# Expert blocks filled by gathers from one-hot matmuls instead of a scatter and a reload

### What is the reference?

```python
rc = gelu(conv1d_same(xt, rc_w1, rc_b1)); rc = conv1d_same(rc, rc_w2, rc_b2)
logits = transpose(rc).reshape(-1, E)                 # E = 10
vals, idx = top_k(logits, 2); gv = softmax(vals)
gates = zeros((N, E)).at[arange(N)[:, None], idx].set(gv)
h = elu(einsum('nd,edh->enh', x2, e_w1) + e_b1)       # d = 128, h = 512
eo = einsum('enh,ehd->end', h, e_w2) + e_b2
y = einsum('end,ne->nd', eo, gates)
sh = conv1d_same(silu(conv1d_same(xt, sh_w1, sh_b1)), sh_w2, sh_b2)
z = x + y + sh
return layernorm(z) * ln_g + ln_b                     # added to the residual stream
```

### What does the change do?

The kernel writes the token rows in token order to DRAM by one plain transfer (row 0 is zero). VectorE builds from each pair's slot a one-hot of its block (times the pair's row number, in two parts that bf16 holds exactly) and a one-hot of its place in the block; fourteen matmuls multiply them and give, per slot, the row number. GpSimd gathers each block by these numbers, twelve ahead of the loop and eleven inside it, each behind a result scatter. Result buffers go from four to eight. The transposes of the first two blocks move into the last chunk of the shared convolution, the first upward product ahead of the residual; the gate transposes move into blocks 3 to 9; the last tanh moves behind the third block's exponential; VectorE's last two shared products move behind the blocks. The expert list of the weight loads is computed later on VectorE.

```diff
-LOADS = [(0, 2), (2, 6), (6, 14), (14, NB)]
+LOADS = [(0, 2), (2, 6), (6, 12), (12, 16), (16, 20), (20, NB)]
+AHEAD = 12
-NU, NEB, NTT, NY = 4, 4, 3, 4
+NU, NEB, NTT, NY = 4, 4, 3, 8
...
 # SyncE
-            sp.dma_start(xs_fill[:, :, 0:D], zero_s[:]...broadcast_to([P, NB, D])).then_inc(S("xs_zero"), 16)
-            sp.dma_start(xs_fill[:, :, D:XW], spare_id[:]).then_inc(S("xs_zero"), 16)
+            sp.dma_start(x_dram[0:1, 0:D], zero_s[0:1, :]).then_inc(S("x_rows"), 16)
+            sp.wait_ge(S("x3_copied"), 1)
+            sp.wait_ge(S("gk_done"), 2)
+            sp.dma_start(x_dram[1:, :].rearrange("(k p i) d -> p k (i d)", k=TOP, i=NT), x3e.rearrange("p k i d -> p k (i d)"))\
+                .then_inc(S("x_rows"), 16)
             sp.wait_ge(S("own_done"), 1)
             for j in range(EARLY):
                 load_weights(j)
-            sp.wait_ge(S("scattered"), 16 * TOP * NT)
-            for k, (a, b) in enumerate(LOADS):
-                sp.dma_start(xb[:, a:b, :], xs_dram[a * P:b * P, :].rearrange("(j p) d -> p j d", p=P)).then_inc(S(f"ld_xb{k}"), 16)
...
 # GpSimd
-            pool.wait_ge(S("slot_done"), 1)
-            for n in range(TOP * NT):
-                pool.indirect_dma_start(xs_dram, bass.IndirectOffsetOnAxis(ap=slot[:, n:n + 1], axis=0), x3e[:, n // NT, n % NT, :], None)\
-                    .then_inc(S("scattered"), 16)
+            def gather(j):
+                k = [a <= j < b for a, b in LOADS].index(True)
+                pool.indirect_dma_start(xb[:, j, :], None, x_dram, bass.IndirectOffsetOnAxis(ap=ids[:, j:j + 1], axis=0))\
+                    .then_inc(S(f"ld_xb{k}"), 16)
+            pool.wait_ge(S("x_rows"), 16 * 3)
+            pool.wait_ge(S("ids_done"), 1)
+            for j in range(AHEAD):
+                gather(j)
+            for j in range(NB - 1):
+                pool.wait_ge(S("yb_done"), j + 1)
+                pool.indirect_dma_start(ys_dram, bass.IndirectOffsetOnAxis(ap=y_ids[:, j:j + 1], axis=0), yb[:, j % NY, :], None)\
+                    .then_inc(S(f"ys_out{j % NY}"), 16)
+                if AHEAD + j < NB:
+                    gather(AHEAD + j)
...
 # TensorE
+            def slot_ids(k):
+                pe.wait_ge(S("c1_done"), 2)
+                pe.wait_ge(S("in_row_done"), k + 1)
+                for n in range(k * NT, (k + 1) * NT):
+                    ins = mm(ps[ID_BANK][:, 0:2 * NB], in_row[:, n, :], id_cols[:, n].rearrange("p s j -> p (s j)"),
+                             start=(n == 0), stop=(n == TOP * NT - 1))
+                ins.then_inc(S("ids_mm"), 1)
+            slot_ids(0)
             for c in range(2, HC):
...
-                    if c == 2 and m == 2:
-                        gate_transposes()
+                    if c == 2 and m == 1:
+                        slot_ids(1)
+                    if c == 3 and m == 0:
+                        block_x(0)
+                        block_x(1)
...
+            block_up(0)
             residual(Z_BANKS[0], x3, TILES[0])
             shared_down(0, 0)
-            block_x(0)
-            block_x(1)
             residual(Z_BANKS[1], x3, TILES[1])
-            block_up(0)
...
 # VectorE
+            link(V.tensor_tensor(reached[:], by_slot(slot[:], NB - 1), to_slots(iota[:, IOTA_R:IOTA_R + NB - 1], NB - 1), ALU.is_ge))
+            link(V.tensor_reduce(slot_blk[:], reached[:], AX.X, ALU.add))
+            link(V.scalar_tensor_tensor(slot_row[:], slot_blk[:], -float(P), slot[:], ALU.mult, ALU.add))
+            link(V.tensor_tensor(in_blk[:], by_slot(slot_blk[:], NB), to_slots(iota[:, IOTA_B:IOTA_B + NB], NB), ALU.is_equal))
+            V.tensor_tensor(id_cols[:], in_blk[:]...broadcast_to([P, TOP * NT, 2, NB]), parts_id, ALU.mult)
+            for k in range(TOP):
+                sl = slice(k * NT, (k + 1) * NT)
+                V.scalar_tensor_tensor(in_row[:, sl, :], slot_row[:, sl]...broadcast_to([P, NT, P]),
+                                       float(NT), rows_s[:, R_PLACE:R_PLACE + 1, :].broadcast_to([P, NT, P]),
+                                       ALU.mult, ALU.is_equal).then_inc(S("in_row_done"), 1)
...
             shared_sums(0)
+            owners()
             for c in range(HC - 2):
                 shared(c)
                 shared_sums(c + 1)
+                if c == 0:
+                    gates_of()
+                    y_places()
             shared_sums(HC - 1)
-            shared(HC - 2)
-            shared(HC - 1)
...
                 if step < NB:
                     block_x(step)
                 block_elu(step - 2)
+            shared(HC - 2)
+            shared(HC - 1)
```

More of the change, by code:

```diff
@@ L65 @@
 C_ID = C_ZERO + 1
-C_HALF = C_ID + 2 * NT
+C_HALF = C_ID + 4 * NT
 C_N = C_HALF + 1
-XW, X_ID, X_GATE = D + 2, D, D + 1
+XW, X_GATE = D + 1, D
 R_TOK, R_GAMMA, R_RC2, R_LNG, R_LNB, R_IOTA, R_PLACE = range(7)
 R_N = 7
-IOTA_E, IOTA_P, IOTA_B, IOTA_T = 0, 16, 32, 64
+IOTA_E, IOTA_P, IOTA_B, IOTA_T, IOTA_R, IOTA_S = 0, 16, 32, 55, 62, 84
 FAR = 100.0
@@ L103 @@
 M_BANK = [{1: 0, 2: 1, 0: 2, 3: 3}, {1: 4, 2: 6, 0: 7, 3: 5}]
-G_BANK = (4, 3)
+G_COL, G_STEP = 2 * P, 3
 PAIRS = {1: (0, NP), 0: (1, NP), 2: (0, NP - 1)}
@@ L119, in conv_pieces, with build @@
     return out
-def build(nc, xT, wtok, wqkvo, wrc1, wrc2, wsh1, wsh2, wexp, b2sh, cols, rows, brow, ident, tri, upper, spare_ids, out):
+def build(nc, xT, wtok, wqkvo, wrc1, wrc2, wsh1, wsh2, wexp, b2sh, cols, rows, brow, ident, upper, out):
     with ExitStack() as ctx:
@@ L215, in build @@
         xb = sb("xb", [P, NB, XW])
-        xid = sb("xid", [P, NB], I32)
+        ids = sb("ids", [P, NB], I32)
+        y_ids = sb("y_ids", [P, NB], I32)
+        ids_f = sb("ids_f", [P, NB])
+        spare_of = sb("spare_of", [P, NB])
         xTb = sb("xTb", [P, 2, P])
@@ L236, in build @@
         nblk = sb("nblk", [P, E])
-        ahead = sb("ahead", [P, E, E])
         bst = sb("bst", [P, E])
@@ L241, in build @@
         placed = sb("placed", [P, TOP, NT, E])
-        slot_f = sb("slot_f", [P, TOP * NT])
-        slot = sb("slot", [P, TOP * NT], I32)
+        slot = sb("slot", [P, TOP * NT])
         past = sb("past", [1, NB, E])
@@ L253, in build @@
         gates = sb("gates", [P, NT, E + 1])
-        xs_dram = nc.dram_tensor("xs_rows", (NB * P, XW), F32, kind="Internal").ap()
-        ys_dram = nc.dram_tensor("ys_rows", ((TOP * N + NB * P), D), F32, kind="Internal").ap()
+        reached = sb("reached", [P, TOP * NT, NB - 1])
+        slot_blk = sb("slot_blk", [P, TOP * NT])
+        slot_row = sb("slot_row", [P, TOP * NT])
+        in_blk = sb("in_blk", [P, TOP * NT, NB])
+        in_row = sb("in_row", [P, TOP * NT, P], BF16)
+        id_cols = sb("id_cols", [P, TOP * NT, 2, NB], BF16)
+        both = sb("both", [P, NT + 1, E], BF16)
+        x_dram = nc.dram_tensor("x_rows", (1 + TOP * N, XW), F32, kind="Internal").ap()
+        ys_dram = nc.dram_tensor("ys_rows", (1 + TOP * N + NB, D), F32, kind="Internal").ap()
         psum = ctx.enter_context(nc.psum_tensor("psum", [P, 8, 512], F32))
@@ L380, in _ @@
             sp.dma_start(rows_s[:, R_TOK + 1:, :], rows[:, R_TOK + 1:, :]).then_inc(S("ld_cst"), 16)
-            for dst, src in ((cols_s, cols), (tri_s, tri), (upper_s, upper)):
+            for dst, src in ((cols_s, cols), (upper_s, upper)):
                 sp.dma_start(dst[:], src).then_inc(S("ld_cst"), 16)
@@ L492, in _ @@
             pool.tensor_tensor(wu12_l[:, 0], wu12[:, 0], wu_h[:, 1], ALU.subtract).then_inc(S("wu1_l"), 1)
[L493 to L496, removed]
-            pool.wait_ge(S("slot_done"), 1)
-            for n in range(TOP * NT):
-                pool.indirect_dma_start(xs_dram, bass.IndirectOffsetOnAxis(ap=slot[:, n:n + 1], axis=0), x3e[:, n // NT, n % NT, :], None)\
-                    .then_inc(S("scattered"), 16)
[L501 to L510, removed]
+            def gather(j):
[6 more added lines that the diff above has]
+                gather(j)
+            pool.wait_ge(S("ys_zero"), 16)
+            pool.wait_ge(S("y_ids_done"), 1)
+            for j in range(NB - 1):
[4 more added lines that the diff above has]
+                    gather(AHEAD + j)
             for done, k in enumerate((1, 0)):
@@ L646, in _ @@
             contexts(0)
-            pe.wait_ge(S("sub1"), 1)
+            pe.wait_ge(S("sub_done"), 2)
             contexts(3)
@@ L652, in residual @@
                 mm(ps[bank][:, 0:len(tiles) * D], ident_s[:], src[:, tiles[0]:tiles[-1] + 1, :], start=True, stop=False)
-            pe.wait_ge(S("sub2"), 1)
-            pe.wait_ge(S("inv3"), 1)
+            pe.wait_ge(S("sub_done"), 3)
+            pe.wait_ge(S("inv_done"), 4)
             def context_transposes(k):
@@ L724, in block_x @@
                     if j == a:
-                        pe.wait_ge(S(f"ld_xb{k}"), 16)
+                        pe.wait_ge(S(f"ld_xb{k}"), 16 * (LOADS[k][1] - a))
                 if j < 2:
@@ L729, in block_x @@
                     pe.wait_ge(S("xTb_done"), j - 1)
+                i = j - G_STEP
```

(117 more changed lines are left out.)

32 lines of the change are left out of this document (9 added, 23 removed).

### What does the profiler show before the change?

The page is one execution under the profiler, slowest core; times in us unless marked ns, Lnnn a source line. Parts: engine busy times, 40 slices in busy tenths (PEclk is TensorE's granted clock), DMA queues, the critical chain, the costliest instruction groups (busy, mean ns, idle before and its releaser), DMA issues.

```text
span 160.1 us, 3076 instructions
## 1 busy us (share of the span) xinstructions
PE 151.9 (95%) x1015; PEld 134.4 (84%) x1015; DVE 129.0 (81%) x349; ACT 78.2 (49%) x195; POOL 87.0 (54%) x77
## 2 busy tenths in 40 slices
PE   7999899999999999999999999999999999999970
PEld 2598689899985658889899987999999999989830
DVE  0069999979998999879977766999999999893591
ACT  2322947201035779952034314677777777741040
POOL 1073799999999684001777720056464454542050
PEclk9999999999999999999999999999999999999999
DMA  5899999985960000000199119999999995101604
GB/s 151 274 411 410 268 197 278 215 100 98 184 111 2 0 0 6 0 0 0 50 247 373 60 49 274 374 395 377 310 336 274 323 313 188 34 33 30 219 0 115
DMA packets 19697, 28.35 MB, mean 177 GB/s; under 512 B 4982, under 2 KB 14337, under 8 KB 19682
## 3 DMA queue, kind: packets, MB, share of 16 engines
q1 hardware_dynamic: 17062, 21.47, 43.8%
q0 software_dynamic: 1696, 5.52, 14.4%
q10 hardware_dynamic: 924, 1.17, 2.7%
HBM read 19.73 MB, written 5.28 MB: 156 GB/s over the span
## 4 chain that ended last, share of the span: by engine, by line
PE 65%; DVE 11%; POOL 9%; DMA 6%; issue 4%; ACT 1%; DVEq 0%; POOLq 0%
PE psum L756 13%; PE psum L627 13%; PE psum L744 12%; POOL xs_rows L499 8%; PE psum L558 5%; PE psum L535 4%; DMA xT_s<-xT 3%; PE psum L716 3%; PE psum L858 3%; PE psum L552 2%; DVE stats L1145 2%; PE psum L731 2%; DVE raw L1290 1%; DMA xs_rows<-xT_s,slot 1%; DMA xb<-xs_rows 1%
## 5 line engine op out<-in xcount | busy, mean ns | idle before, releaser
L509 POOL DMA_INDIRECT ys_rows<-yb,xid x22 | 21.5, 977 | 25.9 <-ACT yb L1102 18.2
L1092 ACT ACTIVATE wu<-psum,wring 128x128 f32<-128x128 f32 x92 | 26.0, 371 | 9.5 <-PE psum L744 9.5
L1412 DVE SCALAR_TENSOR_TENSOR tb<-psum,wring,wu 128x128 f32<-128x128 f32 x92 | 25.9, 344 | 0.8
L756 PE MATMUL psum<-wring,tb 128*128 128x128 f32 x184 | 24.8, 278 | 0.1
L744 PE MATMUL psum<-xTb,wring 128*128 128x128 f32 x184 | 24.3, 275 | 0.0
L499 POOL DMA_INDIRECT xs_rows<-xT_s,slot x14 | 14.1, 1009 | 17.5 <-DVE slot L1343 13.6
L756 PEld LDWEIGHTS psum<-wring,tb 128*128 128x128 f32 x184 | 22.3, 191 | 0.6 <-DVE tb L1412 0.3
L744 PEld LDWEIGHTS psum<-xTb,wring 128*128 128x128 f32 x184 | 22.4, 192 | 0.5 <-issue 0.5
L627 PE MATMUL psum<-prod,ident_s 128*128 128x196 f32 (+1 forms) x120 | 21.6, 341 | 0.0
L627 PEld LDWEIGHTS psum<-prod,ident_s 128*128 128x128 f32 x120 | 21.1, 190 | 0.0
L360 POOL TENSOR_TENSOR prod<-es,vt 128x3136 f32<-128x3136 f32 x3 | 19.3, 6522 | 0.0
(11 more groups left out here) (183 smaller groups left out, 276.5 us busy)
## 6 DMA issues: line engine op xcount, KB each, us to landing
wring<-wexp SPq DMA_DIRECT2D x23, 514.0 KB, 4.9
wu<-raw POOLq DMA_DIRECT2D x2, 1536.0 KB, 11.8
raw<-wsh SPq DMA_DIRECT2D x2, 768.0 KB, 8.6
xs_rows<-zero_s SPq DMA_DIRECT2D x1, 1472.0 KB, 16.2
ys_rows<-zero_s SPq DMA_DIRECT2D x1, 896.0 KB, 17.5
xT_s<-xT SPq DMA_DIRECT2D x2, 384.0 KB, 6.0
wu<-wsh SPq DMA_DIRECT2D x1, 768.0 KB, 6.6
xb<-xs_rows SPq DMA_DIRECT2D x1, 585.0 KB, 6.0
```

The lines of the kernel that those rows point to most:

```text
L509: pool.indirect_dma_start(ys_dram, bass.IndirectOffsetOnAxis(ap=xid[:, j:j + 1], axis=0), yb[:, j % NY, :], None)\
L756: ins = mm(ps[Y_BANK][:, 0:D], tb[:, j % NTT, c, :], wring[:, j % NR, W2 + c * P:W2 + (c + 1) * P], start=(c == 0), stop=(c == HC - 1))
L1092: ins = A(eb[:, j % NEB, c, :], ps[U_BANKS[j % NU]][:, c * P:(c + 1) * P], ACT.Exp, bias=wring[:, j % NR, B1 + c:B1 + c + 1])
L1412: ins = V.scalar_tensor_tensor(tb[:, j % NTT, c, :], ps[U_BANKS[j % NU]][:, c * P:(c + 1) * P], wring[:, j % NR, B1 + c:B1 + c + 1], eb[:, ...
```

### What were the times without the change?

| | us |
|---|---|
| median of three runs | 162.38 (162.07 to 162.84) |
| time of the profiled execution | 161.94 |
| span of the profiled execution | 160.1 |
| TensorE busy (matmul) | 151.9, 95% |
| VectorE busy | 129.0, 81% |
| ScalarE busy | 78.2, 49% |
| GpSimd busy | 87.0, 54% |
| chain that ended last: TensorE | 65% |
| chain that ended last: VectorE, GpSimd, DMA | 11%, 9%, 6% |

### Faster or slower?

Slower: a run takes 2.8% more time than it did.

| | before | after |
|---|---|---|
| median of ten runs, us | 162.63 (161.86 to 163.68) | 167.0 (166.51 to 168.3) |
| ratio, 95% interval | | 1.028 (1.024 to 1.032) |
| time of the profiled execution, us | 161.94 | 168.27 |
| span of the profiled execution, us | 160.1 | 166.5 |
| TensorE busy, us | 151.9 | 154.0 |

The change made the kernel 2.8% slower. The forecast was 162.2 us, and its range ended at 163.7 us. Where an execution ran in a slower state of the chip, the ratios leave it out, and so do the times of the two experiments with only three executions. The profiled execution of after lies in the upper part of its runs, 1.3 us over the median.

The account below looks back on a forecast made before the run. TensorE was taken to bound the kernel where the change acts. 162.4 us less 0.6 regained around the first blocks plus 0.4 for one-hot matmuls gave about 162.2 us, 8 times in 10 between 160.9 and 163.7 us.

Parts of the forecast that it names:

- The step that failed: Block loop: GpSimd falls 0.6 us behind per block, 7 us in all; twelve gathers ahead and eight buffers cover that.
- The rival: Block loop and tail: dearer gathers or late VectorE tail return last rows late, about 164.2 us; slower by over 0.5%: 0.24.
- the last block's one-hot matrix is made in time: End of the blocks: behind two moved products of 1.3 us each, it ends about when TensorE wants it, little to spare.
- The gain at the start: First blocks: moved transposes and an earlier first upward product recover 0.6 us of some 0.7 us without issue.
- fourteen small matmuls: Added on TensorE: fourteen one-hot matmuls of 46 columns, costing about 0.4 us.
- The early comparisons: VectorE near 77 to 82 us: about 4 us of added comparisons, 4.7 us idle up to 96.7 us, no stall expected.

Follow-up runs that it names:

- the two experiments with only three executions: Changed kernel with VectorE's last two shared products back ahead of the blocks, 165.89 us; changed kernel with gathers counted in groups of two, 165.53 us.

### Why was the prediction wrong?

The change was forecast to leave the time alone, 162.2 us, and it took 167.0 us, 2.8% longer.

- **The main cause is late gathers.** From block 12 on GpSimd issues one gather behind every result scatter. TensorE waited 0.62 us at block 12 and 2.17 us at block 16, and after the longer wait ran for 3 us at the 1.2 GHz level. With sixteen gathers issued ahead of the loop in place of twelve, and nothing else altered, no block waited and the ratio to the kernel before fell from 1.028 to 1.007. The late gathers with what followed from them were about 2.1% of the 2.8%, some 3.4 us; the profiled execution had 3.1 us of such waits.
- **The step that failed** was the sentence that twelve gathers ahead and eight buffers cover GpSimd's falling behind, which put late rows at nothing in the sum. The rate was right: 2.5 us forecast for a gather and a scatter, 2.57 to 2.6 us measured, against 1.9 us for a block. The buffers did hold; no kernel waited for one. But the lead was never set against two things. Landing takes long beside the weight loads: gathers took 3.2 to 6.8 us from issue to landing, median 4.8. And rows are counted by fours: block 12, reached at 117.9 us, waits for block 15's gather, issued at 112.82 and landed at about 118.6 us, though its own had been issued at 105.06. Counting by twos did not cure it (ratio 1.013, 1.002 to 1.023): the wait moved to block 20 and was 2.75 us, since the deficit of 0.67 us per block goes on growing and block 21's gather took 7.59 us to land. Whether waiting for each block's own gather alone would do was not measured. The Trainium skill ("DMA: Bandwidth & Descriptors", section "Why a DMA increments its semaphore by 16 and not by 1") says that only the full count means that all data landed, and that two transfers in flight on one semaphore can fill each other's count. That is why a shared semaphore was awaited for the whole group here; no run shows one that passed early.
- **The rival was right in one half.** The forecast's way to slower, gathers dearer than scatters or VectorE's tail late, so that the last rows return late, was priced at 164.2 us. A gather was no dearer in GpSimd (0.98 us as a mean; the scatters took 1.05, and 0.99 without the last). The results did come back late, and the tail was 1.7 us longer. But the main cause, rows that TensorE waits for in the middle of the loop, stands in neither half.
- **VectorE's tail was the second cause.** The forecast only checked that the last block's one-hot matrix is made in time, and it was. It missed that the second of the two moved products, four instructions of 1.29 us together, runs beside GpSimd's last scatter. That scatter took 2.18 us, and 1.33 us before. Moving the two products alone in the kernel before gave 2.16 us and a ratio of 1.004 (1.000 to 1.008). With sixteen gathers ahead, bringing the products and the tanh back took the ratio from 1.007 to 1.0005. In the profiles of these two the tail became 0.9 us shorter, with the scatter back at 1.35 us, and the blocks 0.5 us shorter, as TensorE no longer waits for ScalarE behind the tanh. The other half of the longer tail stays open: with both edits it is still 17.0 us against 16.1, and the results are fetched 3.7 us after the last scatter's issue and not 2.9. The Trainium skill ("SBUF — State Buffer", section "SBUF: two separate sides") says that a VectorE operation with two SBUF inputs and a GpSimd operation that reads SBUF lock each other out of a shared port pair for a whole instruction. The moved product reads two SBUF tensors, and the longer scatter agrees with it. So do the kernels without the product there: the one-hot comparison, which also reads two SBUF tensors, still ran for 0.5 us when the scatter was issued, and the scatter took 1.33 us in place of 0.97. No run looks at the port itself.
- **The gain at the start was there, but mostly not the one that was forecast.** The forecast allowed 0.6 us back at the start of the blocks, less 0.4 us for fourteen small matmuls. The matmuls took 0.37 us by starts. From the matmuls that count the experts' tokens to the first downward product it was 29.1 us, and 30.0 before. That gain of 0.9 us is a sum: 0.7 from the seven gate transposes that stood ahead of the blocks, 0.4 from the convolution's products, 0.3 around the first blocks, less 0.4 for the small matmuls and 0.1 for the first gate transpose in its new place. Only the 0.3 is what the forecast had put at 0.6; TensorE now waits 0.35 us for ScalarE ahead of the first upward product. The gate transposes cost 0.8 us inside the blocks, so they are no gain at the end. The products came faster, three matmuls every 0.54 us and not 0.56, and no run shows why.
- **The early comparisons were free.** VectorE's extra work ended at 81 us and stalled nothing.

What made the clock fall stays open. In the changed kernel 2.2 us of an almost idle TensorE ended just before 3 us at half clock, but a wait of 2.75 us with the gathers counted by twos and one of 1.65 us with the two products put back ahead of the blocks were not followed by it. The Trainium skill ("TensorE: Matmul & The Clock Gate", section "Part 1: The HAM clock gate") names the two levels, 1.2 and 2.4 GHz; the matmul rows, 1.94 us for eight and then 1.06, agree. The fall does not explain the spread of the changed kernel: its five other executions of 168.1 to 168.4 us had a mean granted clock of 0.988 to 0.996, like the faster ones. Open too is why a gather needs up to 7.6 us to land; the weight loads beside it are the likely load, but no run took them away.

### What carries over to other kernels?

When an engine issues two transfers for each step of a loop, compare its period with the step's, and then follow the deficit to the last step: what has to cover it is the lead, less the landing time as measured in that stretch, less the wait for the whole group that shares a semaphore. Transfers that can be issued ahead of the loop while the issuing engine is idle helped more here than finer waits inside it: four more gathers ahead gave back 2.1%, counting by twos 1.5% with an interval of 1% to either side. Work moved from a full stretch to the tail has to be checked against what GpSimd issues there, not only against the matmul that needs its result.

### What did the runs show of the hardware?

An indirect transfer took longer to issue on GpSimd while VectorE worked on two SBUF sources: the last scatter took 2.16 to 2.18 us in the four kernels that have a shared product of 1.29 us beside it, and 1.17 to 1.35 us in the four where a one-hot comparison ran on for 0.3 to 0.5 us; most others took 0.96 to 1.0 us. In each of them the extra time is about what VectorE's operation still had to run, less 0.1 us. An indirect gather of 128 rows beside weight loads of 514 KB per block landed 3.2 to 7.6 us after its issue. GpSimd issued gathers one behind the other every 1.25 us, and a gather and a scatter in turn every 2.57 us.
